# A DLRM tower on one core: which blocks look up nine tables and which ten, and a Gram in two halves

## The chip, the core and the metric

One NeuronCore of a Trainium2 chip runs the whole program. The metric is the device time of one execution in microseconds (us); lower is better. Engines are named as in the profile: PE is TensorE (PEld its weight loads), DVE is VectorE, ACT is ScalarE, POOL is GpSimd, SP is SyncE, which here only issues DMAs.

## The reference, cut to what matters

```python
# ids (2048, 26), 26 tables of (1000 to 125000, 128), r_dense_features (2048, 128), all fp32
e = stack([tbl_f[ids[:, f]] for f in range(26)], axis=1)         # (2048, 26, 128)
sd = einsum('bfd,bd->bf', e, dense)                              # 26 products with the dense row
ss = einsum('bfd,bgd->bfg', e, e)[:, iu, ju]                     # 325 pairs of tables
h = concatenate([dense, sd, ss, dense], axis=1)                  # (2048, 607)
h = maximum(h @ W_top1 + b_top1, 0)                              # 512
h = maximum(h @ W_top2 + b_top2, 0)                              # 256
y = h @ W_top3                                                   # (2048, 1)
```

## The kernel before, in words

The 2048 rows are 16 tiles of 128 (N = 16); two tiles, here called tile a and tile b, make a block (T = 2), so there are 8 blocks, s = 0 to 7. For every row of the batch 27 items (26 table rows and the dense row) are brought into eT with the feature dimension on the partitions; then one small product of a row's 27 items with themselves gives all pairs (the Gram), and two dense layers and a dot product follow.

**Two ways to fetch a table row.** Sixteen tables are always gathered: POOL issues an indirect DMA for each table and tile (L328), 16 a tile in four groups of four (`QUADS`, k = 0 to 3), into `rows[t % 2]`. Group k of tile t may be overwritten when PE has turned group k of tile t - 2 (semaphore `turned`). The ten small tables of `LOOKED` (at most 1024 rows) can be kept in SBUF, and a row is looked up by matmul: DVE compares the ids with the row numbers (`compare_ids`, L594, 8 instructions for each pair of tables) into a one-hot matrix, and PE multiplies it with the table (`look_up`, 8 chunks, each once with the high part of the table, L353, and once with the low part, L355). A pair of tables (q = 0 to 4) is looked up at a time, and ACT copies it to eT (`looked_out`, L489).

**Nine or ten.** The tenth table (and in block 0 the ninth too) is gathered by POOL in some blocks (`gather_extra`, L307, two DMAs for each table, one a tile) and turned by PE in `turn_extra` (L362). `TEN = 5`: blocks 0 to 4 gather the tenth table, blocks 5 to 7 look it up. `gather_extra(s)` is issued in tile 2s ahead of its group k = 3, and for s > 0 waits until all pairs of block s - 1 are done. Since its two DMAs are part of POOL's one queue, all gathers behind them come later. In all POOL issues 268 gathers: 256 for the sixteen tables, 4 in block 0 and 2 in each of four more blocks.

**PE's order**, written out by hand in `any_block` (L437), a loop over the 8 blocks: pairs 0 to 3, with the second layer-1 input of the last tile (`turn_feats`, behind pair 0) and groups 0 to 2 of tile a (`turn`, L388) between them; `last_pair`; group 3 of tile a; layer 1 of the block before's tile b (`layer1`, L418 and L423, 4 output chunks m of 8 matmul records each); Gram of tile a (`gram`, L400, 128 matmuls in the source, 256 records in the trace); groups 0 and 1 of tile b; layer 2 of the block before's tile b (L433); group 2 of tile b; `turn_feats` of tile a (L410); group 3 of tile b; layer 1 of tile a; Gram of tile b; layer 2 of tile a. Each `turn` waits for its group's gathers to land. Layer 1 writes chunks 0 and 1 to one PSUM bank and 2 and 3 to the other; ACT copies each pair of chunks with the ReLU (`h1_out`, L513), and layer 2 reads them.

**ACT and DVE.** ACT also copies what was turned to eT (`items_out`, L500; `dense_out`, L494) and the transposed features (`feats_out`, L507). DVE, besides the comparisons, transposes each Gram (`features`, L599, and seven small copies, L606 to L616), and does the last layer (L624, L627).

**The start.** The ten tables arrive one by one in three SBUF slots. ACT copies each to `table_hi` (L481, rounded to fp32r), and for tables 0 to 7 also to PSUM (`hi_for_low`, L480: the bank of the Gram, or the two banks mx of the layers), so that DVE can subtract that from the table (`table_low`, L579) to get `table_lo`. For tables 8 and 9 DVE subtracts `table_hi` itself, so that both inputs are in SBUF. DVE's L643 adds the two dense parts of W_top1.

**SP** loads ids for the comparisons (L226), the dense tiles (L234) and the weights, each behind a wait for its buffer; `load_dense` for a tile b waits until layer 1 of the tile that held its buffer is done, and the ids of pairs 3 and 4 of the next block are queued behind it.

Of the kernel before, what the change touches and what calls it, by code (L numbers as in the profile page):

```python
# [44 lines left out]
def dlrm_tower_kernel(nc, dense_columns, ids, id_columns, tables, W_top1, b_top1, W_top2, b_top2, W_top3, y):  # L45
    fp32 = mybir.dt.float32
    fp32r = mybir.dt.float32r
# [10 lines left out]
    T = 2  # L58
# [13 lines left out]


    NM0 = 8
    TEN = 5
    PAIRS, PAIRS0 = NM // 2, NM0 // 2
    RAW = 3

    HOT = 3

    RAW_AT = (0, 1, 2, 0, 1, 2, 0, 1, 2, 0)
    RAW_COUNT = [RAW_AT[:j + 1].count(RAW_AT[j]) for j in range(NM)]
    order = slot_order(F)
    assert PAIRS == 5 and PAIRS0 == 4 and ITEMS == 27
# [30 lines left out]
    with ctx:  # L115
# [174 lines left out]
        @block.gpsimd  # L290
        def _(pool):
            pool.iota(row_of[:, :], pattern=[[1, VC]], base=0, channel_multiplier=VC,
                      allow_small_or_imprecise_dtypes=True).then_inc(row_of_ok, 1)
            pool.memset(ident[:, :], 0.0).then_inc(ident_zero, 1)
            pool.wait_ge(ident_zero, 1)
            pool.affine_select(out=ident[:, :], in_=ident[:, :], compare_op=ALU.not_equal, fill=1.0,
                               base=0, pattern=[[-1, P]], channel_multiplier=1).then_inc(ident_ok, 1)
            def gather_extra(s):

                if s > 0:  # L300

                    pool.wait_ge(looked_up, PAIRS * s)
                    pool.sem_inc(pool_steps, 1)
                for h in range(0 if s == 0 else 1, 2):
                    for i in range(T):
                        f = LOOKED[NM0 + h]
                        pool.indirect_dma_start(  # L307
                            extra[h][:, i, :], None, tables[f],
                            bass.IndirectOffsetOnAxis(ids_sb[:, T * s + i, f:f + 1], 0)
                        ).then_inc(extra_in, 16)  # L310

            for t in range(N):
                if t < T:
                    pool.wait_ge(ids_first_in if t == 0 else ids_in, 16)
                    pool.sem_inc(pool_steps, 1)
                for k in range(FILLS):
                    if t % T == 0 and k == FILLS - 1 and t < T * TEN:
                        if t == 0:
                            pool.wait_ge(ids_in, 16)
                            pool.sem_inc(pool_steps, 1)  # L320
                        gather_extra(t // T)
                    if t >= T:

                        pool.wait_ge(turned, FILLS * (t - T) + k + 1)
                        pool.sem_inc(pool_steps, 1)
                    for x in QUADS[k]:
                        f = order[x]
                        pool.indirect_dma_start(  # L328
                            rows[t % T][:, x - NM, :], None, tables[f],
                            bass.IndirectOffsetOnAxis(ids_sb[:, t, f:f + 1], 0)  # L330
                        ).then_inc(rows_in[t % T][k], 16)

        @block.tensor
        def _(pe):
# [25 lines left out]
            def turn_extra(q, h):  # L360
                for i in range(T):
                    last_mm = pe.transpose(lk[q % 2][:, h, P * i:P * i + P], extra[h][:, i, :], ident[:, :])  # L362
                return last_mm

            def last_pair(s):

                q = PAIRS - 1
                pe.wait_ge(looked_copied, PAIRS * s + q)
                with pe.If(s > 0):
                    pe.wait_ge(onehot_ok[q % HOT], VC * len(range(q % HOT, PAIRS, HOT)) * s + VC * (q // HOT + 1))  # L370
                    pe.wait_ge(hi_ok, NM)
                    pe.wait_ge(lo_ok, NM)
                    look_up(q, 0)
                with pe.If(s < 1):
                    pe.wait_ge(extra_in, 16 * 2 * T)
                    turn_extra(q, 0)
                with pe.If(s > TEN - 1):
                    look_up(q, 1).then_inc(looked_up, 1)
                with pe.If(s < TEN):
                    pe.wait_ge(extra_in, 16 * T * s + 16 * 2 * T)  # L380
                    turn_extra(q, 1).then_inc(looked_up, 1)

            def turn(s, i, k):

# [3 lines left out]
                    last_mm = pe.transpose(tp[(FILLS * i + k) % 2][:, j, :], rows[i][:, x - NM, :], ident[:, :])  # L388
                last_mm.then_inc(turned, 1)

            def gram(s, i):

                pe.wait_ge(looked_copied, PAIRS * s + PAIRS + 1)
                pe.wait_ge(turned_copied, T * FILLS * s + FILLS * i + FILLS + 1)
                pe.wait_ge(dense_copied, T * s + i + 1)
                pe.wait_ge(gram_turned, T * s + i + 1)
                for at in range(GT):
                    for c in range(GS):
                        items = eT[:, P * i + GT * c + at, 0:ITEMS]
                        last_mm = pe.matmul(gm[SLOT * c:SLOT * c + ITEMS, at, 0:ITEMS], items, items,  # L400
                                            start=True, stop=True)
                last_mm.then_inc(gram_done, 1)


            def turn_feats(t, i):
# [4 lines left out]
                    last_mm = pe.transpose(mx[0][0:ZK, k, :], feats[i][:, ZK * k:ZK * k + ZK], ident[:, :])  # L410
                last_mm.then_inc(mx_filled, 1)

            def layer1(t, i):

                pe.wait_ge(h2_taken, t + 1)
                for m in range(M1):
                    out = mx[1 - m // 2]
                    pe.matmul(out[:, m % 2, :], w1s[:, P * m:P * m + P], dT[:, i, :], start=True, stop=False)  # L418
                    if m == 0:
# [17 lines left out]
            def any_block(s):  # L437
# [6 lines left out]
                        turn(s, 0, q - 1)  # L444
                last_pair(s)
                turn(s, 0, FILLS - 1)
                with pe.If(s > 0):
                    layer1(T * s - 1, 1)
                gram(s, 0)
                turn(s, 1, 0)  # L450
                turn(s, 1, 1)
                with pe.If(s > 0):
# [4 lines left out]

                pe.wait_ge(w1s_ok, 1)
                pe.wait_ge(w1_in, 16)
                layer1(T * s, 0)  # L460
                gram(s, 1)
                pe.wait_ge(w2_in, 16)
                layer2(T * s)

# [1 line left out]
            with pe.Fori(0, S) as s:  # L466
                any_block(s)
            turn_feats(N - 1, 1)
            layer1(N - 1, 1)
            layer2(N - 1)  # L470

        @block.scalar
        def _(act):
            def table_high(j):
                act.wait_ge(raw_in[RAW_AT[j]], 16 * RAW_COUNT[j])
                if j < NM0:
                    if j >= 2:

                        act.wait_ge(lo_ok, j - 1)
                    act.activation(hi_for_low[j % 2].bitcast(fp32r), raw_table(j), ACT.Copy).then_inc(hi_for_low_ok, 1)  # L480
                act.activation(table_hi[:, j, :, :].rearrange("p c d -> p (c d)"), raw_table(j),  # L481
                               ACT.Copy).then_inc(hi_ok, 1)

# [86 lines left out]
        @block.vector  # L570
        def _(dve):
            def table_low(j):
                if j < NM0:
                    dve.wait_ge(hi_for_low_ok, j + 1)
                    high = hi_for_low[j % 2]
                else:
                    dve.wait_ge(hi_ok, j + 1)
                    high = table_hi[:, j, :, :].rearrange("p c d -> p (c d)").bitcast(fp32)
                dve.tensor_tensor(table_lo[:, j, :, :].rearrange("p c d -> p (c d)"), raw_table(j), high,  # L579
                                  ALU.subtract).then_inc(lo_ok, 1)  # L580

            def compare_ids(s, q):
# [121 lines left out]
```

## Time and profile before

| what | value |
|---|---|
| runs of the kernel, median of 3 | 365.65 us (365.32 to 367.21) |
| the profiled execution, its own time | 365.62 us |
| its span, first to last instruction | 363.4 us |
| what lies around the span | 2.22 us |
| mean granted TensorE clock | 0.991 |
| busy: PE, PEld, DVE, ACT, POOL | 89%, 84%, 72%, 31%, 70% |
| DMA | 36.63 MB, 101 GB/s in the mean |

Busy shares are read with care: matmuls overlap each other, so a busy PE can still be waiting for its next instruction, and POOL's 70% leaves out 0.30 us between any two gathers in which it only issues. "Issue" in a list of waits is time for which the profile shows nothing that was waited for.

### The profile page before, as it was taken

The numbers are of one execution on the slowest core, as the hardware profiler recorded it, in microseconds if no ns is written. First come the engines' busy times: TensorE is split into PE (matmuls) and PEld (weight loads), VectorE is DVE, ScalarE is ACT, GpSimd is POOL, SyncE is SP. The second block draws the span as 40 slices with busy tenths as digits, with TensorE's granted clock in tenths as the row PEclk, the third lists the DMA queues.
The fourth block names the chain that finished last, engine by engine and source line by source line (L and its number), as shares of the span: only waits on it lengthen the run. The fifth ranks groups of instructions, "written<-read, shape, count | busy, mean of one in ns | idle before, by whom it ended". The sixth has DMA issues, their size and how long they took to land.

```text
span 363.4 us, 14159 instructions
## 1 busy us (share of the span) xinstructions
PE 322.5 (89%) x6236; PEld 305.6 (84%) x6236; DVE 261.7 (72%) x500; ACT 111.0 (31%) x219; POOL 255.9 (70%) x275
## 2 busy tenths in 40 slices
PE   0465876999999999999799997999999999999996
PEld 0454866999889978998689987999889998899985
DVE  3999868699749976698837976399467987492221
ACT  3658321123303322132312333122231323023331
POOL 5777777777777777777777777777777777777300
PEclk9999889999999999999999999999999999999999
DMA  5966843334332343133232442224331333311100
GB/s 208 314 224 200 269 117 88 83 92 111 80 87 84 92 107 88 56 104 102 70 93 58 103 116 70 74 80 112 90 87 52 113 95 77 87 57 51 36 0 3
DMA packets 20381, 36.63 MB, mean 101 GB/s; under 512 B 6253, under 2 KB 9197, under 8 KB 20364
## 3 DMA queue, kind: packets, MB, share of 16 engines
q1 hardware_dynamic: 11788, 18.85, 17.9%
q0 software_dynamic: 8576, 17.58, 17.6%
q8 instruction: 7, 0.11, 0.1%
q14 instruction: 10, 0.08, 0.1%
HBM read 36.40 MB, written 0.01 MB: 100 GB/s over the span
## 4 chain that ended last, share of the span: by engine, by line
POOL 39%; PE 37%; issue 13%; DVE 7%; DMA 2%; ACT 1%; POOLq 0%; SPq 0%; DVEq 0%
POOL rows L328 37%; PE lk L353 8%; PE lk L355 8%; PE mx L423 6%; PE gm L400 6%; DVE onehot L594 4%; PE mx L433 4%; PE tp L388 3%; POOL last_rows L307 2%; DVE table_lo L579 2%; PE mx L418 2%; DMA idb<-in_id_columns_dram 1%; DMA rows<-in_tbl_dram,ids_sb 1%; ACT eT L500 1%; ACT featsT L507 0%
## 5 line engine op out<-in xcount | busy, mean ns | idle before, releaser
L328 POOL DMA_INDIRECT rows<-in_tbl_dram,ids_sb x256 | 243.8, 952 | 79.5 <-issue 77.4
L594 DVE TENSOR_SCALAR onehot<-idb,row_of 128x513 fp32r<-128x513 int32 x312 | 205.9, 741 | 24.6 <-PE lk L355 18.5
L353 PE MATMUL lk<-onehot,table_hi 128*128 128x256 f32 x592 | 148.7, 291 | 21.8 <-DVE table_lo L579 21.8
L355 PE MATMUL lk<-onehot,table_lo 128*128 128x256 f32 x592 | 144.6, 284 | 0.0
L353 PEld LDWEIGHTS lk<-onehot,table_hi 128*128 128x128 f32 x592 | 113.8, 192 | 22.6 <-issue 22.4
L355 PEld LDWEIGHTS lk<-onehot,table_lo 128*128 128x128 f32 x592 | 113.7, 192 | 0.2
L489 ACT ACTIVATE eT<-lk 128x512 f32<-128x512 f32 x40 | 26.7, 668 | 142.5 <-PE lk L355 137.0
L599 DVE STREAM_TRANSPOSE gram_i<-gm 128x864 f32<-128x864 f32 x16 | 17.3, 1083 | 63.3 <-PE gm L400 63.3
L400 PE MATMUL gm<-eT 128*27 128x27 f32 x4096 | 52.8, 194 | 10.6 <-issue 4.3
L400 PEld LDWEIGHTS gm<-eT 128*27 128x27 f32 x4096 | 44.0, 104 | 19.8 <-issue 16.9
L423 PE MATMUL mx<-featsT,weights 117*128 117x128 f32 x384 | 54.2, 277 | 0.7 <-ACT featsT L507 0.2
L500 ACT ACTIVATE eT<-tp 128x512 f32<-128x512 f32 x64 | 39.0, 625 | 46.3 <-PE tp L388 42.6
L423 PEld LDWEIGHTS mx<-featsT,weights 117*128 117x128 f32 x384 | 48.4, 193 | 1.6 <-ACT featsT L507 1.6
L388 PE MATMUL tp<-ident,rows 128*128 128x128 f32 x256 | 38.1, 277 | 5.1 <-DMA rows<-in_tbl_dram,ids_sb 4.4
L388 PEld LDWEIGHTS tp<-ident,rows 128*128 128x128 f32 x256 | 29.7, 142 | 6.9 <-issue 4.8
L433 PE MATMUL mx<-weights,h1T 128*128 128x256 f32 x128 | 31.2, 386 | 0.0
L513 ACT ACTIVATE h1T<-mx,b 128x128 f32<-128x128 f32 x64 | 20.0, 363 | 36.6 <-PE mx L423 36.6
L433 PEld LDWEIGHTS mx<-weights,h1T 128*128 128x128 f32 x128 | 23.0, 190 | 3.0 <-ACT h1T L513 0.3
L418 PE MATMUL mx<-dT,weights 128*128 128x128 f32 x128 | 25.1, 277 | 0.0
L418 PEld LDWEIGHTS mx<-dT,weights 128*128 128x128 f32 x128 | 19.6, 193 | 0.1
L624 DVE TENSOR_TENSOR h<-mx,b 128x256 f32<-128x256 f32 x16 | 6.7, 420 | 9.5 <-PE mx L433 9.4
L307 POOL DMA_INDIRECT last_rows<-in_tbl_dram,ids_sb x10 | 9.4, 945 | 3.1 <-issue 3.1
(34 smaller groups left out, 100.4 us busy)
## 6 DMA issues: line engine op xcount, KB each, us to landing
idb<-in_id_columns_dram SPq DMA_DIRECT2D x39, 258.0 KB
weights<-in_tbl_dram SPq DMA_DIRECT2D x10, 512.0 KB, 5.2
rows<-in_tbl_dram,ids_sb POOLq DMA_INDIRECT x256, 2.5
dT<-in_r_dense_features_dram SPq DMA_DIRECT2D x16, 64.0 KB
weights<-in_W_top_dram SPq DMA_DIRECT2D x1, 702.0 KB
weights<-in_W_top_dram SPq DMA_DIRECT2D x1, 512.0 KB, 5.4
h1T<-in_W_top_dram SPq DMA_DIRECT2D x1, 256.0 KB, 8.9
weights<-in_W_top_dram SPq DMA_DIRECT2D x1, 256.0 KB, 3.4
```

The lines of the kernel that those rows point to most:

```text
L328: pool.indirect_dma_start(rows[t % T][:, x - NM, :], None, tables[f], bass.IndirectOffsetOnAxis(ids_sb[:, t, f:f + 1], 0)).then_inc(rows_i ...
L353: pe.matmul(lk[q % 2][:, h, :], table_hi[:, j, c, :], onehot[q % HOT][:, c, BS * h:BS * h + BS], start=(c == 0), stop=False)
L355: last_mm = pe.matmul(lk[q % 2][:, h, :], table_lo[:, j, c, :], onehot[q % HOT][:, c, BS * h:BS * h + BS], start=False, stop=(c == VC - 1))
L388: last_mm = pe.transpose(tp[(FILLS * i + k) % 2][:, j, :], rows[i][:, x - NM, :], ident[:, :])
L400: last_mm = pe.matmul(gm[SLOT * c:SLOT * c + ITEMS, at, 0:ITEMS], items, items, start=True, stop=True)
L418: pe.matmul(out[:, m % 2, :], w1s[:, P * m:P * m + P], dT[:, i, :], start=True, stop=False)
L423: last_mm = pe.matmul(out[:, m % 2, :], w1[:, k, P * m:P * m + P], featsT[:, k, :], start=False, stop=(k == ZC - 1))
L433: last_mm = pe.matmul(mx[1][:, 0:M2, :].rearrange("p m b -> p (m b)"), h1T[:, k, :], w2[:, k, :], start=(k == 0), stop=(k == M1 - 1))
L489: act.activation(eT[:, :, 2 * q:2 * q + 2], lk[q % 2][:, :, :].rearrange("p f n -> p n f"), ACT.Copy).then_inc(looked_copied, 1)
L500: act.activation(eT[:, P * (t % T):P * (t % T) + P, quad[0]:quad[0] + len(quad)], tp[n % 2][:, 0:len(quad), :].rearrange("p f n -> p n f") ...
L513: last_op = act.activation(h1T[:, m, :], mx[i % 2][:, j, :], ACT.Relu, bias=b1[:, m:m + 1])
L594: dve.tensor_scalar(onehot[q % HOT][:, c, 0:IDP * IDW], idb[n % 2][:, :, 0:IDW], row_of[:, c:c + 1], None, ALU.is_equal).then_inc(onehot_o ...
```

## The change

`TEN` is gone. The tenth table is gathered in blocks 1, 3, 5 and 7 (and 0), and looked up in blocks 2, 4 and 6. The wait of `gather_extra` is looser: for an odd block s it asks only for the pairs of block s - 2, the last that read the buffer. `gram` and `layer1` take a `half`, and each tile's Gram is now: two chunks of layer 1, half the Gram's matmuls, the other two chunks, the other half. Around the second half of layer 1 of the block before's tile b stands a second `If(s > 0)`. For tables 8 and 9 ACT now makes a PSUM copy too, in the banks mx, one after the other, each behind the subtraction that read the copy before, and DVE subtracts from that.

```diff
-    TEN = 5
+    LOW_AT = (0, 1, 0, 1, 0, 1, 0, 1, 1, 1)
...
-                    pool.wait_ge(looked_up, PAIRS * s)
+                    pool.wait_ge(looked_up, PAIRS * max(s - 2, 0) + PAIRS)
...
-                    if t % T == 0 and k == FILLS - 1 and t < T * TEN:
+                    if t % T == 0 and k == FILLS - 1 and (t == 0 or t // T % 2 == 1):
...
+                with pe.If(s < 1):
+                    pe.wait_ge(extra_in, 16 * 2 * T)
+                    turn_extra(q, 0)
+                    turn_extra(q, 1).then_inc(looked_up, 1)
                 with pe.If(s > 0):
...
                     look_up(q, 0)
-                with pe.If(s < 1):
-                    pe.wait_ge(extra_in, 16 * 2 * T)
-                    turn_extra(q, 0)
-                with pe.If(s > TEN - 1):
-                    look_up(q, 1).then_inc(looked_up, 1)
-                with pe.If(s < TEN):
-                    pe.wait_ge(extra_in, 16 * T * s + 16 * 2 * T)
-                    turn_extra(q, 1).then_inc(looked_up, 1)
+                    with pe.If(s % 2 > 0):
+                        pe.wait_ge(extra_in, 16 * s + 16 * (2 * T + 1))
+                        turn_extra(q, 1).then_inc(looked_up, 1)
+                    with pe.If(s % 2 < 1):
+                        look_up(q, 1).then_inc(looked_up, 1)
...
-            def gram(s, i):
+            def gram(s, i, half):
+                if half == 0:
...
-                for at in range(GT):
+                for at in range(GT // 2 * half, GT // 2 * half + GT // 2):
...
-                last_mm.then_inc(gram_done, 1)
+                if half == 1:
+                    last_mm.then_inc(gram_done, 1)
...
-            def layer1(t, i):
-                pe.wait_ge(h2_taken, t + 1)
-                for m in range(M1):
+            def layer1(t, i, half):
+                if half == 0:
+                    pe.wait_ge(h2_taken, t + 1)
+                for m in (2 * half, 2 * half + 1):
...
                 with pe.If(s > 0):
-                    layer1(T * s - 1, 1)
-                gram(s, 0)
+                    layer1(T * s - 1, 1, 0)
+                gram(s, 0, 0)
+                with pe.If(s > 0):
+                    layer1(T * s - 1, 1, 1)
+                gram(s, 0, 1)
...
-                layer1(T * s, 0)
-                gram(s, 1)
+                layer1(T * s, 0, 0)
+                gram(s, 1, 0)
+                layer1(T * s, 0, 1)
+                gram(s, 1, 1)
...
-            layer1(N - 1, 1)
+            layer1(N - 1, 1, 0)
+            layer1(N - 1, 1, 1)
...
-                if j < NM0:
-                    if j >= 2:
-                        act.wait_ge(lo_ok, j - 1)
-                    act.activation(hi_for_low[j % 2].bitcast(fp32r), raw_table(j), ACT.Copy).then_inc(hi_for_low_ok, 1)
+                if j >= 2:
+                    act.wait_ge(lo_ok, j - 1 if j < NM0 else j)
+                act.activation(hi_for_low[LOW_AT[j]].bitcast(fp32r), raw_table(j), ACT.Copy).then_inc(hi_for_low_ok, 1)
...
-                if j < NM0:
-                    dve.wait_ge(hi_for_low_ok, j + 1)
-                    high = hi_for_low[j % 2]
-                else:
-                    dve.wait_ge(hi_ok, j + 1)
-                    high = table_hi[:, j, :, :].rearrange("p c d -> p (c d)").bitcast(fp32)
-                dve.tensor_tensor(table_lo[:, j, :, :].rearrange("p c d -> p (c d)"), raw_table(j), high,
+                dve.wait_ge(hi_for_low_ok, j + 1)
+                dve.tensor_tensor(table_lo[:, j, :, :].rearrange("p c d -> p (c d)"), raw_table(j), hi_for_low[LOW_AT[j]],
                                   ALU.subtract).then_inc(lo_ok, 1)
```

## Rows read from the trace of the kernel before

**Rows 1.** The page, chain that ended last: share of the span by engine
```profile
POOL 39%; PE 37%; issue 13%; DVE 7%; DMA 2%; ACT 1%; POOLq 0%; SPq 0%; DVEq 0%
```
**Rows 2.** Waits of PE and of POOL: us in total, times, longest us
```profile
PE tp L388 <- DMA rows<-in_tbl_dram,ids_sb: 4.4, 2, 2.7
...
PE gm L400 <- issue: 4.3, 2, 2.9
...
POOL rows L328 <- issue: 77.4, 254, 0.3
```
**Rows 3.** Timeline (start us, us), PE: group 3 of tile b, five blocks
```profile
95.80 0.38 PE L388 MATMUL tp<-ident,rows 128*128 128x128 f32 x2
...
136.31 0.41 PE L388 MATMUL tp<-ident,rows 128*128 128x128 f32 x2 [0.37 <-ACT eT L500]
...
179.14 0.41 PE L388 MATMUL tp<-ident,rows 128*128 128x128 f32 x2 [2.67 <-DMA rows<-in_tbl_dram,ids_sb]
...
221.52 0.41 PE L388 MATMUL tp<-ident,rows 128*128 128x128 f32 x2 [1.75 <-DMA rows<-in_tbl_dram,ids_sb]
...
345.24 0.38 PE L388 MATMUL tp<-ident,rows 128*128 128x128 f32 x2
```
**Rows 4.** Last gathers of tiles 7 and 11 (POOL), of 9 (chain), of 15
```profile
176.28 1.16 POOL L328 DMA_INDIRECT rows<-in_tbl_dram,ids_sb  x1 [0.30 <-issue]
...
218.95 2.43 DMA rows<-in_tbl_dram,ids_sb
...
258.92 0.94 POOL L328 DMA_INDIRECT rows<-in_tbl_dram,ids_sb  x1 [0.30 <-issue]
...
338.90 0.94 POOL L328 DMA_INDIRECT rows<-in_tbl_dram,ids_sb  x1 [0.30 <-issue]
```
**Rows 5.** Timeline of POOL, then of DVE, 36 to 42 us
```profile
37.23 1.94 POOL L328 DMA_INDIRECT rows<-in_tbl_dram,ids_sb  x1 [0.30 <-issue]
39.47 0.94 POOL L328 DMA_INDIRECT rows<-in_tbl_dram,ids_sb  x1 [0.31 <-issue]
40.72 1.53 POOL L328 DMA_INDIRECT rows<-in_tbl_dram,ids_sb  x1 [0.30 <-issue]
...
37.14 1.21 DVE L579 TENSOR_TENSOR table_lo<-weights,table_hi 128x1024 fp32r<-128x1024 f32 x1
39.61 0.69 DVE L643 TENSOR_TENSOR weights<-weights,h1T 128x512 f32<-128x512 f32 x1 [1.25 <-DMA weights<-in_W_top_dram]
40.22 1.22 DVE L579 TENSOR_TENSOR table_lo<-weights,table_hi 128x1024 fp32r<-128x1024 f32 x1
```
**Rows 6.** Timeline, PEld then PE: Gram at 225.65 and the last one
```profile
225.65 1.24 PEld L400 LDWEIGHTS gm<-eT 128*27 128x27 f32 x109
227.08 0.59 PEld L400 LDWEIGHTS gm<-eT 128*27 128x27 f32 x57 [0.19 <-issue]
...
225.65 3.80 PE L400 MATMUL gm<-eT 128*27 128x27 f32 x256
...
349.71 2.34 PE L400 MATMUL gm<-eT 128*27 128x27 f32 x256
```
**Rows 7.** Timeline, PE and ACT: layer 1's third chunk, last copy before that Gram
```profile
223.77 0.39 PE L418 MATMUL mx<-dT,weights 128*128 128x128 f32 x2
...
222.70 0.43 ACT L494 ACTIVATE eT<-dT 128x128 f32<-128x128 f32 x1
```
**Rows 8.** Timeline, PE: the last two chunks of layer 1 before the last Gram
```profile
347.83 0.39 PE L418 MATMUL mx<-dT,weights 128*128 128x128 f32 x2
...
348.73 0.39 PE L418 MATMUL mx<-dT,weights 128*128 128x128 f32 x2
```
**Rows 9.** Timeline of PE at 36.26, and windows (PEclk ahead of DMA share, GB/s)
```profile
36.26 0.36 PE L353 MATMUL lk<-onehot,table_hi 128*128 128x256 f32 x1 [3.03 <-DVE table_lo L579]
...
36.20:40.20 4.00, 3.94 (x23) 3.97 (x24) 2.62 (x3) 1.06 (x1) 3.39 (x3) 0.67 0.76 274
...
179.10:183.10 4.00, 3.96 (x36) 3.99 (x36) 2.77 (x5) 1.56 (x4) 3.08 (x4) 1.00 0.19 60
```

More of the change, by code:

```diff
@@ L389, in turn @@
                 last_mm.then_inc(turned, 1)
-            def gram(s, i):
[L393 to L396, printed above, removed]
-                for at in range(GT):
+            def gram(s, i, half):
+                if half == 0:
+                    pe.wait_ge(looked_copied, PAIRS * s + PAIRS + 1)
+                    pe.wait_ge(turned_copied, T * FILLS * s + FILLS * i + FILLS + 1)
+                    pe.wait_ge(dense_copied, T * s + i + 1)
+                    pe.wait_ge(gram_turned, T * s + i + 1)
+                for at in range(GT // 2 * half, GT // 2 * half + GT // 2):
                     for c in range(GS):
```

## The prediction

> **What bounds the kernel now.** I read the chain that ended last first: it is POOL for 39% and PE for 37% [rows 1], so two engines share the end and neither total says enough. The list of waits is next. POOL waits for nothing but its own issue, 0.3 us between any two gathers [rows 2]: its 268 gathers are a timetable that runs from first to last. PE waits for gathered rows twice, 4.4 us in all [rows 2], and the timeline says where: at the last group of tile b (tiles 7 and 9) [rows 3]. After 221.52 it waits for rows no more: there PE is the bound, with ten tables to look up in each block.
>
> So the kernel has two halves. Up to block 4 POOL is late, since each block has 34 gathers, and PE with nine tables waits; from block 5 on POOL has 32, and PE with ten is late. The last group of tile 15 shows how far apart they end: its last gather is issued at 338.90 [rows 4], and PE turns it at 345.24 [rows 3]. For tile 9 the last gather was issued at 218.95 and landed 2.43 us later [rows 4], and PE started 0.14 after that [rows 3]. So issue plus 2.57 us is when a waiting PE can turn the rows: 341.47 for tile 15. PE comes 3.77 us late.
>
> The sum is made against the profiled execution: span 363.4 us, 2.22 us around it, 365.62 in all, 0.03 below the median of the three runs.
>
> **Part 1, nine and ten in turns: PE.** No lookup and no gather is added or removed. The five turns of [rows 3] give PE's pace without waits. Nine tables: 40.51 - 0.37, 42.83 - 2.67 and 42.38 - 1.75 give 40.14, 40.16 and 40.63, mean 40.31. Ten tables: 345.24 - 221.52 is 123.72 for three blocks, but the Gram of tile 14 in it, behind the last gather, ran like the last Gram, 2.34 us against 3.80 [rows 6]; with 1.46 added, 41.73 a block. In the new order three blocks of ten (2, 4, 6) and three of nine (3, 5, 7) lie between the turns at 95.80 and the last: 95.80 + 125.19 + 120.93 = 341.92. That is 3.3 us ahead of 345.24: the waits for rows are gone (4.8 us with the 0.37), and 1.46 is given back because the Gram of tile 14 now runs beside gathers.
>
> **Part 1: the rows.** Two gathers fewer lie ahead of tiles 5 to 7 and 10 to 13, four fewer ahead of tile 9, none fewer ahead of tile 15. A gather is 0.94 + 0.30. Tile 7's rows, last gather at 176.28, come 2.5 us earlier, tile 11's, 258.92, as well [rows 4]; PE gets there at 177.8 and 259.9, behind them. The looser wait of `gather_extra` costs and gains nothing, as POOL never waits there.
>
> **Part 2, the PSUM copy of tables 8 and 9.** This looks like two more copies on ACT, but its effect is on POOL. Two gathers took 1.94 and 1.53 us in place of 0.94, and both ended 0.82 us after DVE's two subtractions with both inputs in SBUF [rows 5]. That is 1.00 + 0.59 = 1.59 us by which every later gather is late. With one input in PSUM that goes. One such instruction stays, L643 at 39.61 for 0.69: the gather at 39.47 had started ahead of it and kept its 0.94 [rows 5]. One gap earlier, the gather would be issued near 39.73, inside L643, and end at 40.30 + 0.82 = 41.12 and not at 40.67. So 0.45 comes back, and I take 1.14; the ends are 1.59 (no collision) and 0 (something else blocks them). The copies themselves I cost at nothing: ACT waits for tables there, and DVE's subtraction waits for a memset or for L643 anyway. Without that cover it would be about a microsecond for each on block 0, where PE has slack against POOL.
>
> The Trainium skill, SBUF — State Buffer, under who interferes with whom, states this as a rule: a DVE instruction with two SBUF inputs and a GpSimd instruction that reads SBUF exclude each other, and whichever starts first keeps the ports. By it L643 gives the same 0.45 only if the gather starts second; the trace has the case where it starts first.
>
> **Part 3, the Gram in halves.** A Gram beside gathers takes 3.80 us and one after the last gather 2.34 [rows 6]. The weight loads show why: 109 come at full pace in 1.24 us, then there are gaps of some 0.19 us marked issue [rows 6], two for each 1.25 us of POOL's cadence. So PE starts a Gram with some instructions in hand and then is fed too slowly. The 128th load lies 0.20 into the second piece, 1.63 us after the start. If layer 1's two chunks (1.8 us, slow enough to be fed) fill the stock again, two halves take 3.26 plus the last matmul's tail, about 3.4: 0.4 saved. Each Gram gets two more changes between layer 1 and Gram; the last chunk takes 349.71 - 348.73 = 0.98 where the one before took 0.90 [rows 6, 8], so 0.08 each, 0.16 in all. Net 0.24 a Gram; between nothing in hand (-0.16) and all gaps gone (+1.3). For 13 Grams ahead of the last turn that is 3.1 us: PE arrives at 338.8.
>
> The half Gram now starts 1.8 us sooner behind its turn. Its last input, the dense copy, ends at 223.13, and the third chunk starts at 223.77 [rows 7]: 0.64 of cover is left, and without it each microsecond of lateness would be PE's. Layer 2 follows the last chunk by half a Gram; the ReLU copies need less. `gram_done` moves with the Gram. SP: the dense load and the two ids loads behind it come half a Gram later, a block ahead of use. The second `If` and the nested ones around the lookups are costed at nothing where PE has work in hand; where it has none, see the rivals.
>
> **The sum.** Rows of tile 15: 338.90 - 1.14 + 2.57 = 340.33. PE is there at 338.8, so for the first time POOL sets the end. From a turn that waited for its rows to the Gram took 225.65 - 221.52 = 4.13 [rows 3, 6]; from the last Gram to the end 363.4 - 349.71 = 13.69 [rows 6]; and 0.16 for the halves. 340.33 + 17.98 = 358.3, with 2.22 around it **360.5 us**, 5.1 below.
>
> **Rivals.**
> - *The halves give nothing; PE stays the bound.* The gaps return at once in each half. Then 341.92 + 18.16 (from the last turn, at 345.24, to 363.4) = 360.1, time 362.3; with 0.16 for 13 Grams lost, 364.4. For it: how many instructions are in hand is read from one pattern. Against it: the 109 loads at full pace.
> - *The gathers don't move.* Part 2 doesn't do what it says for POOL: other DVE work falls on the gathers. The gather at 176.28 took 1.16 [rows 4], so such collisions exist elsewhere. Then 341.47 + 17.98 = 359.5, time 361.7.
> - *Changes between layer 1 and Gram cost more.* At 0.25 us net for each of 13 Grams, PE's 341.92 becomes 345.2, and the time is 365.6: no change.
> - *Slower: the new `If` meets a PE with nothing in hand.* It stands between two halves of layer 1, behind half a Gram, once in each of seven blocks. The nearest price is block 0, where a Gram stood still twice on issue, 4.3 us in all, the longer 2.9 [rows 2], so 1.4 for the shorter. Seven times 1.4 less the 3.1 saved is 6.7 on 341.92: span 366.8, time 369.0. It decides from 1.2 us each. Against it: both stalls are in the first pass through the loop, and the `If`s that exist show none later.
> The Trainium skill, Runtime: NRT & Kernel Launch, Instruction fetch mechanics, says that a branch taken out of the fetched window stalls until its target is loaded; by that only block 0 would pay, since for s > 0 the new `If` falls through. No row here separates the two.
>
> **PE's clock.** After an idle time of 3.03 us the window from 36.20 shows a granted clock of 0.67, a mix of 1.2 and 2.4 GHz; after 2.67 us idle the window from 179.10 shows 1.00 [rows 9]. I expect a wait of 1.5 us at the last turn. Were it 3, it could cost 0.33 x 4.0 = 1.3 us, time 361.8.
>
> **Chances.** Forecast 0.50; halves give nothing 0.23; gathers don't move 0.10; changes cost more 0.11; slower `If` 0.06. About 0.5% is what a measurement of this kernel can tell from no change, so faster means below 363.8. From the first three, less a little for their upper ends: faster 0.82, same 0.12, slower 0.06. The range goes from 359.3 (no collision at L643, less 0.7 for a luckier landing and scatter) to 364.0, which takes in the first rival with part of its cost.
>
> **What would show it.** Right: L579 at tables 8 and 9 reads mx, and the gathers beside it take 0.94; the last gather is issued near 337.8; PE's waits for rows at tiles 7 and 9 are gone and one of 1 to 2 us stands at tile 15; a Gram is two pieces of about 1.7; the chain of waits is POOL up to the last rows. Wrong: the last turn comes without a wait (PE bound); halves of 1.9 us; issue gaps of over 1 us at the second half of layer 1; a last gather at 338.9.

## The result and the profile after

The changed kernel takes 364.45 us (median of 11 runs, 361.85 to 365.75) against 365.72 for the kernel before (365.20 to 367.59). The ratio is 0.9946, 95% interval 0.9925 to 0.9966. It is faster, by 1.3 us in the medians and 2.0 by the ratio, where 5.1 was forecast, and the median lies 0.45 above the upper end of the range. The profiled execution took 363.13, 1.3 below its own median, with a span of 361.0.

In the new kernel the turns are at L391, the Gram at L404, layer 1 at L424 and L429, the gathers at L329, the low tables at L586. The page's chain of work that ended last, share by engine, answers to [rows 1]:
```profile
PE 82%; DVE 9%; issue 3%; ACT 3%; DMA 2%; SPq 0%; DVEq 0%
```
POOL, at 39% before, is gone from it: PE now carries nearly all of the chain. The list of PE's waits (us in total, times, longest) answers to [rows 2]:
```profile
PE lk L354 <- DVE table_lo L586: 19.1, 4, 13.4
PE gm L404 <- issue: 6.8, 2, 4.1
PE gm L404 <- ACT eT L512: 1.4, 1, 1.4
PE mx L429 <- ACT featsT L519: 0.2, 1, 0.2
```
No line names gathered rows any more. The issue waits have grown from 4.3 to 6.8 us. The timeline has the last turn of tile 15 on PE and its last two gathers on POOL, to set beside [rows 3, 4]:
```profile
342.43 0.60 PE L391 MATMUL tp<-ident,rows 128*128 128x128 f32 x4
...
336.06 0.94 POOL L329 DMA_INDIRECT rows<-in_tbl_dram,ids_sb  x1 [0.30 <-issue]
337.31 0.95 POOL L329 DMA_INDIRECT rows<-in_tbl_dram,ids_sb  x1 [0.30 <-issue]
```
With the 2.57 us of the forecast the rows were ready at 337.31 + 2.57 = 339.88, and PE turns them without a wait at 342.43. So POOL gained 1.59 us on 338.90, and PE 2.81 on 345.24; the forecast had PE at 338.8, waiting for rows until 340.33. The span missed 358.3 by 2.7: 2.10 of it are this last turn, 0.59 are what follows it.

The timeline of PE and of PEld for the Gram of tile 6, in halves beside gathers, answers to [rows 6]:
```profile
169.37 2.01 PE L404 MATMUL gm<-eT 128*27 128x27 f32 x128
171.31 0.49 PE L424 MATMUL mx<-dT,weights 128*128 128x128 f32 x2
...
173.29 1.85 PE L404 MATMUL gm<-eT 128*27 128x27 f32 x128
...
169.37 0.78 PEld L404 LDWEIGHTS gm<-eT 128*27 128x27 f32 x69
170.36 0.56 PEld L404 LDWEIGHTS gm<-eT 128*27 128x27 f32 x54 [0.21 <-issue]
171.11 0.16 PEld L404 LDWEIGHTS gm<-eT 128*27 128x27 f32 x5 [0.19 <-issue]
```
This half loads 69 weights before its first gap, not 109, and the other halves beside gathers load from 57 to 126. It takes 1.94 from its start to layer 1's next chunk, not 1.7: the gaps still fall into the halves.

Behind the gathers there are no gaps. The timeline of PE for the last tile, from its layer 1 to layer 2, to be set beside the same tile without halves further down:
```profile
342.86 0.39 PE L424 MATMUL mx<-dT,weights 128*128 128x128 f32 x2
...
345.11 1.27 PE L404 MATMUL gm<-eT 128*27 128x27 f32 x128
...
348.29 1.27 PE L404 MATMUL gm<-eT 128*27 128x27 f32 x128
349.49 0.70 PE L439 MATMUL mx<-weights,h1T 128*128 128x256 f32 x2
```
From 342.86 to 349.49 is 6.63 us.

Block 0 has the other new row. The timeline of PE at the Gram of tile 0, and the window over its second half (columns as in [rows 9]):
```profile
48.63 1.69 PE L404 MATMUL gm<-eT 128*27 128x27 f32 x115 [4.05 <-issue]
53.02 0.40 PE L404 MATMUL gm<-eT 128*27 128x27 f32 x13 [2.70 <-issue]
...
48.60:53.40 4.80, 2.07 (x129) 1.91 (x129) 0.00 (x0) 0.00 (x0) 3.75 (x4) 0.50 0.43 111
```
The 4.05 us stand exactly between the two halves, where the new second `If` is. The granted clock of this stretch is 0.50, the lower level of 1.2 GHz, behind those 4.05 us without a matmul.

### The profile page after: what moved, and what is told of

Same layout as the page of the kernel before. It is cut to its first block, busy times and chain, and to the rows that moved or that the text cites. A ratio compares the mean times of both kernels' runs of the same rounds, so it can differ in the third digit from the quotient of the medians.

```text
span 361.0 us, 14175 instructions
## 1 busy us (share of the span) xinstructions
PE 326.1 (90%) x6236; PEld 308.2 (85%) x6236; DVE 261.7 (73%) x500; ACT 113.0 (31%) x221; POOL 254.2 (70%) x275
## 4 chain that ended last, share of the span: by engine, by line
PE 82%; DVE 9%; issue 3%; ACT 3%; DMA 2%; SPq 0%; DVEq 0%
PE lk L354 17%; PE lk L356 17%; PE gm L404 14%; PE mx L429 13%; PE mx L439 8%; PE tp L391 7%; DVE onehot L601 6%; PE mx L424 4%; DVE table_lo L586 2%; ACT eT L512 2%; DMA idb<-in_id_columns_dram 1%; DMA weights<-in_tbl_dram 1%; PE mx L415 1%; ACT featsT L519 1%; DVE gram_i L606 0%
## 5 line engine op out<-in xcount | busy, mean ns | idle before, releaser
L329 POOL DMA_INDIRECT rows<-in_tbl_dram,ids_sb x256 | 242.1, 946 | 79.6 <-issue 76.5
L404 PE MATMUL gm<-eT 128*27 128x27 f32 x4096 | 53.9, 194 | 11.7 <-issue 6.8
L404 PEld LDWEIGHTS gm<-eT 128*27 128x27 f32 x4096 | 44.7, 105 | 21.1 <-issue 15.5
L429 PE MATMUL mx<-featsT,weights 117*128 117x128 f32 x384 | 54.2, 277 | 1.0 <-ACT featsT L519 0.2
L429 PEld LDWEIGHTS mx<-featsT,weights 117*128 117x128 f32 x384 | 47.9, 191 | 2.6 <-ACT featsT L519 2.5
L391 PE MATMUL tp<-ident,rows 128*128 128x128 f32 x256 | 38.5, 280 | 0.1
L391 PEld LDWEIGHTS tp<-ident,rows 128*128 128x128 f32 x256 | 30.4, 144 | 1.6 <-issue 0.3
L424 PE MATMUL mx<-dT,weights 128*128 128x128 f32 x128 | 26.3, 286 | 0.2
L424 PEld LDWEIGHTS mx<-dT,weights 128*128 128x128 f32 x128 | 19.3, 190 | 0.8 <-issue 0.2
```

Source lines behind the costliest of these rows:

```text
L329: pool.indirect_dma_start(rows[t % T][:, x - NM, :], None, tables[f], bass.IndirectOffsetOnAxis(ids_sb[:, t, f:f + 1], 0)).then_inc(rows_i ...
L429: last_mm = pe.matmul(out[:, m % 2, :], w1[:, k, P * m:P * m + P], featsT[:, k, :], start=False, stop=(k == ZC - 1))
```

## The experiments

Eleven further kernels, then the changed one and one of the eleven once more; ratios are against the kernel before on the same chip. "Layer 1 and Gram" of a tile is the time from the start of its layer 1 to the next instruction behind its Gram; "beside gathers" is the mean of the 12 tiles 2 to 13, whose Grams run while POOL still gathers, "behind" the last tile. "The loop" is from block 1's first lookup to the last turn.

**Each part alone.** The kernel before with the order of nine and ten and the looser wait only:
```diff
-                    pool.wait_ge(looked_up, PAIRS * s)
+                    pool.wait_ge(looked_up, PAIRS * max(s - 2, 0) + PAIRS)
...
-                    if t % T == 0 and k == FILLS - 1 and t < T * TEN:
+                    if t % T == 0 and k == FILLS - 1 and (t == 0 or t // T % 2 == 1):
...
+                    with pe.If(s % 2 > 0):
...
+                    with pe.If(s % 2 < 1):
```


> Only the order of the blocks is changed (the tenth table gathered in blocks 0, 1, 3, 5, 7, and the looser wait); the Gram is whole and tables 8 and 9 are subtracted from SBUF, as before. Theory A (the new order brings the gain, and PE sets the end after it): the last turn of tile 15 near 341.9 in the profile, span 360.1, time 362.3; its last gather at 338.9 as before, so its rows are ready at 341.5, and PE's waits for rows at tiles 7 and 9 are under 0.5 us in all. Theory B (the gain came from earlier gathers, not from the order): the time stays within 1 us of before, 365 to 366.


Measured: 363.24 us, ratio 0.9935 (0.9916 to 0.9955), at least what the whole change gives (0.9946). Theory A holds for the waits for rows, which are gone, and for the time within 1 us. The last turn comes at 344.58 and not near 341.9, without a wait, because block 1 began at 68.76 (65.39 before): the loop is 275.82 us against 279.85. This profiled execution, 364.95 us, is the longest of the kernel's twelve runs. POOL's last gather is still at 338.90.

With the halves only:
```diff
+                gram(s, 0, 0)
+                with pe.If(s > 0):
+                    layer1(T * s - 1, 1, 1)
+                gram(s, 0, 1)
...
+                layer1(T * s, 0, 0)
+                gram(s, 1, 0)
+                layer1(T * s, 0, 1)
+                gram(s, 1, 1)
```


> Only the Gram in halves on the kernel before. Theory A (in the loop the halves save in the gaps what they lose between layer 1 and Gram, and the second If costs 2 to 3 us once, in the first pass): layer 1 plus Gram still 7.4 to 7.7 us a tile, a standstill on issue of 3 to 5 us at the second If in block 0, which the later waits for rows absorb in part; time 365 to 367. Theory B (the halves save 0.2 us or more a Gram, and the long standstill in block 0 is chance): from block 5 on each tile gains 0.2, time 363 to 364.5, standstills of 4 to 5 us in all in block 0, as before.


Measured: 367.53 us, ratio 1.0071 (1.0048 to 1.0093). Slower, alone, and above both theories. The timeline of PE has the same standstill between the halves in block 0, longer:
```profile
50.84 1.98 PE L401 MATMUL gm<-eT 128*27 128x27 f32 x118 [5.89 <-issue]
53.84 0.34 PE L401 MATMUL gm<-eT 128*27 128x27 f32 x9 [1.03 <-issue]
```
Layer 1 and Gram take 7.61 us beside gathers (7.54 before) and 6.63 behind them (6.30 before). By this the halves are worth +0.07 and +0.33 a tile, not -0.24. Block 1 begins at 69.10, 3.71 later than before, but PE still waits 1.20 us for rows at tile 9, and that turn is only 0.08 late. The 1.5 us that the profiled span grows lie almost all behind it: 1.08 from there to the last turn, 0.34 after it.

With the PSUM copies of tables 8 and 9 only (ACT's side, as in the change, is left out here):
```diff
-                if j < NM0:
-                    dve.wait_ge(hi_for_low_ok, j + 1)
-                    high = hi_for_low[j % 2]
-                else:
...
+                dve.wait_ge(hi_for_low_ok, j + 1)
+                dve.tensor_tensor(table_lo[:, j, :, :].rearrange("p c d -> p (c d)"), raw_table(j), hi_for_low[LOW_AT[j]],
```


> Only the PSUM copy of tables 8 and 9 on the kernel before. Theory A (two DVE subtractions with both inputs in SBUF hold up two gathers by 1.6 us, and up to block 4 POOL's timetable sets PE's): both gathers take 0.94, the last gather is issued at 337.3, the waits for rows at tiles 7 and 9 move 1.6 us earlier with everything behind them, time 364.1 (1.6 us less than before). Theory B (PE would be late anyway): the gathers move, the time stays at 365.7.


Measured: 364.0 us, ratio 0.9958 (0.9935 to 0.9982). The last gather is at 337.10, 1.8 earlier, and the wait for rows at tile 9 is 1.71 long: with the old order POOL was part of the path, and its gain came through, as theory A said (364.1).

**The change without the halves:**
```diff
-                    layer1(T * s - 1, 1, 0)
-                gram(s, 0, 0)
-                with pe.If(s > 0):
-                    layer1(T * s - 1, 1, 1)
-                gram(s, 0, 1)
+                    layer1(T * s - 1, 1)
+                gram(s, 0)
```
and the same for tile b.


> The changed kernel without the halves. Theory A (PE is the bound from block 0 on, gathers have room; the halves bring nothing in the loop and lose in block 0): last turn at 341.5 to 342, last gather at 337.3, time 362.3, 1 to 3 us below the changed kernel in the median and with less scatter. Theory B (the halves do help): 363.1 or more for the profiled run, last turn later than 342.4, time above the changed kernel's 364.45.


Measured: 362.71 us, ratio 0.9919 (0.9891 to 0.9947). Against the order alone the copies bring 0.5 us here, with overlapping intervals, where they brought 1.3 in the old order. The last turn is at 341.84, beside the 341.92 that Part 1 gave for PE, and from there to the end it is 18.16 us, as before. The timeline of PE has the turn that ends block 1, the last turn, and the last tile whole:
```profile
96.72 0.38 PE L390 MATMUL tp<-ident,rows 128*128 128x128 f32 x2
...
341.84 0.60 PE L390 MATMUL tp<-ident,rows 128*128 128x128 f32 x4
342.27 0.39 PE L420 MATMUL mx<-dT,weights 128*128 128x128 f32 x2
...
346.30 2.34 PE L402 MATMUL gm<-eT 128*27 128x27 f32 x256
348.57 1.78 PE L435 MATMUL mx<-weights,h1T 128*128 128x256 f32 x7
```
From layer 1 at 342.27 to layer 2 at 348.57 is 6.30 us, against 6.63 in halves. The changed kernel and this one were then measured again on one chip.


> The changed kernel once more, on the chip of these runs. Both theories: ratio 0.9946 within its interval (0.9925 to 0.9966), no page of instructions at 42 to 44 us and a standstill of 3 to 5 us at the middle of tile 0's Gram. If that standstill is under 1.5 us this time, the second If is not what holds PE up.

> The changed kernel without halves once more, on the same chip. Theory A (the halves and their second If cost 1 to 3 us): ratio 0.990 to 0.993, below the changed kernel's of this call by 0.003 or more. Theory B (the two are the same, what was seen between them was the chip): the two ratios within 0.002 of each other.


Measured: 364.3 us with the halves, ratio 0.9952 (0.9931 to 0.9973), with a standstill of 3.48 us at the middle of tile 0's Gram, and 363.16 without, 0.9916 (0.9887 to 0.9945), as theory A said. The difference is 1.1 to 1.3 us, the same way as in the first pair. The intervals overlap a little, but three of the six runs without halves are shorter than all twelve with them. In the profiled executions it is 1.0: 0.13 up to block 1, 0.59 in the loop, 0.28 behind the last turn.

**Halves for one tile of the block.** From the changed kernel, tile a whole, no second `If`:
```diff
-                gram(s, 0, 0)
-                with pe.If(s > 0):
                     layer1(T * s - 1, 1, 1)
+                gram(s, 0, 0)
                 gram(s, 0, 1)
```


> The changed kernel with halves on tile b only: for tile a layer 1 is done whole, in one If, and then the whole Gram, so the second If is gone. Theory A (the second If costs 2 us or more in the first pass): time 362.7 to 363.3, little above the kernel without halves (362.7), no standstill between two halves in block 0. Theory B (the loss is in the changes between layer 1 and Gram, 0.07 us a tile beside gathers and 0.33 behind them, and the standstills of block 0 are much the same in all kernels): half way between 362.7 and 364.45 or a little above, 363.3 to 363.8. By both, layer 1 plus Gram of tile a 7.4 to 7.5 us, of tile b 7.7 to 7.8 beside gathers.


and, the other way round, tile b whole:
```diff
-                gram(s, 1, 0)
                 layer1(T * s, 0, 1)
+                gram(s, 1, 0)
                 gram(s, 1, 1)
```


> The changed kernel with halves on tile a only, so with the second If and without the halves of tile b. Theory A (the If): 364 to 364.5, nearly all of the changed kernel's loss, with a standstill of 3 us or more between the two halves of tile 0's Gram. Theory B (changes between layer 1 and Gram): 363.3 to 363.8, and the standstills of block 0 add up to 5 to 7 us as in the kernels without the If.


Measured: 362.18 us, ratio 0.9904 (0.9883 to 0.9926), with halves on b; 366.04, ratio 1.0023 (0.9995 to 1.005), with halves on a. The standstill between halves (3.42 us) comes back with the second `If` and is absent without it. Both times lie outside their theories, the first below (362.7 to 363.8), the second above (363.3 to 364.5). The loops, 278.42 and 277.56 us, are both longer than with both tiles split (276.31): layer 1 and Gram take 7.73 beside gathers in each. The nine traces without halves have 7.51 to 7.59, the three with both tiles split 7.61 to 7.64. The halves are not worth a fixed amount a tile. Why splitting one tile costs more than splitting both is not settled; nor why the tiles left whole got longer too, 7.62 for tile a in the first kernel and 7.89 for tile b in the second, where the kernel without halves has 7.39 and 7.68. The 3.9 us between the two medians are not in the loop: block 1 began at 63.97 in the first and 68.07 in the second. Part of that may be the second `If`, but block 0 differs as much between kernels that don't have it (63.12 to 68.76).

**Four quarters on tile b**, to multiply the cost of a change between the two kinds of work (from the version without halves):
```diff
-                layer1(T * s, 0)
-                gram(s, 1)
+                for m in range(M1):
+                    layer1(T * s, 0, (m,))
+                    gram(s, 1, m, M1)
```


> The changed kernel with whole Grams for tile a and, for tile b, four quarters, each behind one chunk of layer 1. Theory A (each change from Gram back to layer 1 and on costs 0.33 us, and a quarter's 64 loads come at full pace out of what PE has in hand): layer 1 plus Gram of the last tile behind the gathers 6.3 + 3 x 0.33 = 7.3 us; beside gathers 7.3 to 7.6 with 0.25 for the dense copy that is not yet ready, so no longer than whole (7.6 to 7.7) and 0.2 shorter than halves; time 362.5 to 363.3. Theory B (chunks do not refill, gaps come at the same rate however the Gram is cut): beside gathers 7.7 + 0.8 = 8.4 us, time 367 to 368.


Measured: 362.42 us, ratio 0.9927 (0.9908 to 0.9946). The timeline of PE at the last tile, where no gather runs any more:
```profile
341.32 0.39 PE L423 MATMUL mx<-dT,weights 128*128 128x128 f32 x2
...
342.68 0.74 PE L403 MATMUL gm<-eT 128*27 128x27 f32 x64
343.35 0.49 PE L423 MATMUL mx<-dT,weights 128*128 128x128 f32 x2
...
344.44 0.74 PE L403 MATMUL gm<-eT 128*27 128x27 f32 x64
...
347.95 0.74 PE L403 MATMUL gm<-eT 128*27 128x27 f32 x64
348.62 0.70 PE L438 MATMUL mx<-weights,h1T 128*128 128x256 f32 x2
```
From 341.32 to 348.62 is 7.30 us, against 6.30 whole and 6.63 in halves: 1.00 for three return trips and 0.33 for one. So a trip from Gram to layer 1 and back costs 0.33 us, at a granted clock of 1.00. Beside gathers tile b takes 7.85 us in four pieces, against 7.68 whole. That is above theory A's 7.6 and below theory B's 8.4: the shorter pieces escape part of the gaps, not enough to pay for the trips. The time, a little below theory A's, goes with a block 1 that began at 63.12, the earliest of all.

**Does a late start of block 1 reach the end?** In the kernel before, and in the version without halves, SP waits for the first Gram ahead of the load of layer 1's weights, so that block 0 runs later and nothing else changes:
```diff
+            sp.wait_ge(gram_done, 1)
```


> The kernel before, with one wait added on SP: the load of W_top1's pair rows waits for tile 0's Gram, so PE's first layer 1 comes some us later; nothing else changes. Theory A (up to block 4 POOL's timetable sets the pace and takes up what PE loses in block 0): time within 0.5 us of 365.3 for a loss of up to 3 us. Theory B (PE's chain runs through from the start): the time grows by the loss.

> The same wait on the changed kernel without halves. Theory A (in the new order PE is the bound from block 0 on, so that every us lost in the first pass is lost at the end): time 362.7 plus the loss, first layer 1 later by as much as in the other kernel. Theory B (both kernels have the same room): no more than in the other kernel, within 0.5 us of 362.7.


Measured: 366.27 us, ratio 1.0028 (1.0005 to 1.0051), in the kernel before: block 1 began 2.34 later and the last turn came 0.11 later (345.35). The wait for rows at tile 7 was gone, the one at tile 9 was 2.66 long, and the loop was 2.23 shorter. The median is 0.76 above that of the kernel before on this chip: more than theory A's 0.5, far less than the loss.

In the new order: 363.67, ratio 0.9981 (0.9955 to 1.0007), where the same kernel without the wait has 0.9919 and 0.9916. Block 1 began 1.25 later than in its first profile and the last turn came 0.91 later (342.75); against its second profile these are 1.17 and 0.18. So this pair alone doesn't show how much of a late start comes through. The six profiles in the new order without halves, two of them from the next experiment, do so together: block 1 begins between 66.31 and 68.76 in them, and the loop always takes 275.14 to 276.18 us, with no shortening for the late ones, where in the old order it went from 279.85 to 277.62.

**What the second `If` does.** From the version without halves: an `If` with nothing in it but a wait that was met long before, in the middle of tile a's Gram; and, in another kernel, layer 1 of tile b in two `If`s back to back, ahead of a whole Gram.
```diff
-                gram(s, 0)
+                gram(s, 0, 0, 2)
+                with pe.If(s > 0):
+                    pe.wait_ge(gram_turned, T * s + 1)
+                gram(s, 0, 1, 2)
```
```diff
-                    layer1(T * s - 1, 1)
+                    layer1(T * s - 1, 1, (0, 1))
+                with pe.If(s > 0):
+                    layer1(T * s - 1, 1, (2, 3))
```


> The changed kernel without halves, but with an If (s > 0) in the middle of tile a's Gram whose body is one wait that is already met: the branch of the second If without the layer 1 half it jumps over. Theory A (a branch at that place, taken in block 0, is enough to hold up PE's next page of instructions): no page arrives at 42 to 44 us, a standstill of 3 us or more at the middle of tile 0's Gram, time 364.5 to 366. Theory B (what costs is the jump over half of layer 1, or the halves themselves): a page at 42 to 44 us, standstills of 5 us in all as in the kernel without the If, time 362.5 to 363.

> The changed kernel without halves, layer 1 of tile b in two Ifs one right behind the other, then the whole Gram: two branches, but both ahead of the Gram. Theory A (the place of the branch counts: behind half a Gram PE has nothing in hand and the next page is not asked for): page at 42 to 44 us, time 362.5 to 363.2. Theory B (every further If costs, wherever it stands): time 364 to 366.


Measured: 363.15 us, ratio 0.9917 (0.9885 to 0.9949), and 362.49, ratio 0.9897 (0.9862 to 0.9932). So a branch at that place is not enough, against theory A of the first; the second comes out at its theory A. The timeline of PE with the small `If`:
```profile
42.92 1.73 PE L403 MATMUL gm<-eT 128*27 128x27 f32 x116 [1.41 <-ACT eT L507]
45.02 2.12 PE L403 MATMUL gm<-eT 128*27 128x27 f32 x127 [0.37 <-issue]
49.83 0.40 PE L403 MATMUL gm<-eT 128*27 128x27 f32 x13 [2.69 <-issue]
```
The standstill at the small `If` is 0.37 us. The DMA queues name what differs. For 42 to 46 us they read (packets, MB, share of 16 engines) in the changed kernel
```profile
q1 hardware_dynamic: 422, 0.73, 57.6%
q0 software_dynamic: 106, 0.21, 16.4%
q14 instruction: 1, 0.01, 0.5%
```
and with the small `If`
```profile
q1 hardware_dynamic: 408, 0.70, 63.4%
q0 software_dynamic: 98, 0.19, 16.3%
q8 instruction: 1, 0.02, 2.1%
```
Queue q8 moves instructions: in the changed kernel six packets of some 16 KB in the first pass through the loop, none in the later passes and one behind it. Which engine they are for isn't named; that they are PE's is inferred from when they come. With the second `If` around half of layer 1 (both profiles of the changed kernel, the halves alone, the halves on a) no packet comes between 42 and 45 us; the next one comes at 46 (48 for the halves alone), and PE goes on some 3 us later. In the eleven other traces, the kernel before among them, one comes at 42 or 43. PE stands still on issue in tile 0's Gram in those as well, by 1.2 to 3.1 us, so at most the standstill at the middle is the `If`'s.

## Why the prediction was wrong, step by step

**Part 1, the order: right in its sizes, to 0.08 by luck.** Without halves the last turn came at 341.84 (forecast 341.92) and in the second profile at 342.57. In the first, three blocks of ten took 124.94 us (forecast 125.19) and three of nine 120.18 (120.93), 1.00 less together, but they started from a turn at 96.72 and not at 95.80: two misses that cancel. The waits for rows are gone.

**Part 2, the PSUM copies: right.** The timelines of POOL and DVE where [rows 5] has the 1.94 and 1.53:
```profile
37.34 0.94 POOL L329 DMA_INDIRECT rows<-in_tbl_dram,ids_sb  x1 [0.30 <-issue]
...
39.84 0.94 POOL L329 DMA_INDIRECT rows<-in_tbl_dram,ids_sb  x1 [0.30 <-issue]
41.08 0.94 POOL L329 DMA_INDIRECT rows<-in_tbl_dram,ids_sb  x1 [0.30 <-issue]
...
36.92 1.22 DVE L586 TENSOR_TENSOR table_lo<-weights,mx 128x1024 fp32r<-128x1024 f32 x1
40.50 0.69 DVE L650 TENSOR_TENSOR weights<-weights,h1T 128x512 f32<-128x512 f32 x1 [2.36 <-DMA weights<-in_W_top_dram]
41.11 1.21 DVE L586 TENSOR_TENSOR table_lo<-weights,mx 128x1024 fp32r<-128x1024 f32 x1
```
The gathers here take 0.94, and the full 1.59 us is gained and kept to the last gather. The collision that I priced at 0.45 did not arise in this execution: the addition (now L650) waited for its own DMA and came 0.89 later than before, when a gather had already started. In the second profile of the changed kernel it came early, at 39.70, and the timelines of POOL and DVE have the collision:
```profile
39.85 1.36 POOL L329 DMA_INDIRECT rows<-in_tbl_dram,ids_sb  x1 [0.30 <-issue]
...
39.70 0.69 DVE L650 TENSOR_TENSOR weights<-weights,h1T 128x512 f32<-128x512 f32 x1 [1.29 <-DMA weights<-in_W_top_dram]
```
The gather takes 0.42 longer and ends 0.82 behind the addition, as the forecast had it. With the halves on a the same happens to a gather at 39.98 (1.23). So 1.59 and 1.14 both occur, by when that DMA lands. The last gather was at 338.57 in that second profile, with other long gathers on the way (1.15 at 139.05, 1.14 at 303.35), so POOL's gain there was 0.33. The rule of the Trainium skill, SBUF — State Buffer, "Who interferes with whom", is borne out in both points: with one input in PSUM the 1.00 and 0.59 went, and the gather is held up where it starts behind the addition and not where it starts ahead. But with PE as the bound POOL's gain is worth little: in the first profile the rows wait 2.55 us for PE.

**Part 3, the halves: the step that failed.** The term was -0.24 us for each of 13 Grams, 0.4 saved and 0.16 paid. Measured were +0.07 beside gathers and +0.33 behind the last gather, where there is nothing to save. If the trip costs the same 0.33 beside gathers, which no run shows by itself, 0.26 is saved there. Both sizes were off. The price was read from one pair of chunks, 0.98 against 0.90 [rows 6, 8], which shows only one way of the trip. The saving took one Gram with 109 loads at full pace for all; the half at 169.37 had 69. By 13 x 0.31 PE had 4.0 us more to do than assumed (the last turn came 3.6 behind 338.8), so POOL could not become the bound, and the forecast's last 1.5 us of wait never came.

This is the first rival, PE stays the bound, with a chance of 0.23, and its price is that of the third, trips that cost more, at +0.07 net and not +0.25. That the first rival's upper end, 364.4, lies beside the measured 364.45 is luck: it has 0.16 lost a Gram and the last turn at 344.0, where the two traces have 342.43 and 343.29.

**The end.** From the last turn to the end the sum took 17.98, with 0.16 for the halves; it is 18.57. Of the 0.59 too little, 0.17 is the trip (0.33 and not 0.16). Another 0.34 is the step from the turn to the Gram, read at tile 9, where PE had waited for rows (4.13). The last tile before took 4.47: at a turn without a wait, the first chunk of layer 1 is 0.36 longer.

**The second `If`: right place, wrong passes.** The slower rival put 1.4 us on it in seven blocks. It stalls once, in block 0, the only one that jumps, for 3.4 to 5.9 us, and later never. The Trainium skill, Runtime: NRT & Kernel Launch, "Instruction fetch mechanics", states that a taken branch whose target isn't loaded waits for it. The traces agree as far as they go, with the packet missing at 42 us; why the jump over a wait, or two `If`s ahead of the Gram, leave the packet in its place was not found. In the changed kernel the stall isn't lost in full, since the next Gram in block 0 then doesn't stand still at all (2.90 before), and block 1 begins at 66.12 and 66.52 where the version without halves has 66.31 and 66.39. By these traces it costs 0.1 at most; with the halves alone and the halves on a, where block 1 began at 69.10 and 68.07, it could be more.

**Block 0 as a fixed start: a step I did not see as one.** I took PE's sum from one trace, 95.80, as if block 0 always ended there. Before, that was harmless, as the waits for rows absorbed 2.2 us of lateness; with PE as the bound the loop no longer shortens for a late start. Block 1 begins between 63.1 and 69.1 us in these kernels. It may be why one profile sits 1.3 below the median, but the timed runs carry no trace, so it is argued, not shown. The scatter doesn't decide it: the changed kernel's runs spread over 3.9 us, and over 1.9 in the second series, those of the kernel before over 2.4 to 4.6.

**What is best.** The versions with the order, the PSUM copies and tile a's Gram whole, 362.18 to 363.16 us (ratios 0.9897 to 0.9927), are faster than the kernel before and have lower medians than the changed one. Their intervals overlap, and in the profiles those with tile b split owe their times to an early block 1, so the simplest of them, without halves, is the one to keep.

## What to carry to other kernels

Before interleaving two kinds of matmul to hide the gaps of one, price a whole return trip at a place where the gaps are absent; here it was 0.33 us against an inferred 0.26 saved. When a change removes the waits that separate two engines' timetables, everything ahead of them, the first pass above all, can move from harmless to paid. An `If` that jumps over a large body in the first pass can cost a standstill even if it falls through in all later ones, so look at the first pass by itself.

## What the runs showed of the hardware

- A return trip between a Gram of 27-column matmuls and layer 1's 128-column ones costs 0.33 us at a granted clock of 1.00.
- Where PE jumped over half of layer 1 between two halves of a Gram in block 0, it stood still for 4.05, 3.48, 5.89 and 3.42 us, with the next instruction packet 3 to 6 us later than in the other traces. With an `If` around one wait at the same place it stood still for 0.37.
- A gather that started 0.15 us behind a DVE addition with two SBUF inputs took 1.36 us; one that started 0.66 ahead of it kept its 0.94.
- With whole Grams, layer 1 and Gram beside gathers took from 7.16 to 8.09 us for single tiles, with the gaps of 0.19 us at different loads each time. What sets this stays open, as does what sets the start of block 1.
